# A four-layer attention and convolution kernel: fewer dummy products in the mask branch, the gated map's sums on VectorE, and two convolution steps moved

### What is the reference?

```python
h = _conv(h, w3, b3) * cm3 * s_mask
y = _hswish(_conv(jnp.concatenate([xh, xw], axis=2), w1, b1))   # row and column means of h
out = h * sigmoid(_conv(yh, wh, bh)) * sigmoid(_conv(yw, ww, bw)).T
return relu(out + identity)
```

### Which lines change?

The diff makes three edits. The constants SPIN_A to SPIN_E each lose one: 14 dummies for 19, which are 28 records for 38. The sums of images 1 to 3 move from GpSimd's list to VectorE's; `t3_first` becomes `add_gated(b)` for every image, each put right behind its column gate, and `max_self(0)` moves ahead of image 3's gates and sum. Steps 11 and 12 of the "cam" convolution are put ahead of `s_transpose(2)`; step 13 stays between it and `s_transpose(3)`. Semaphore `t3_first` goes; `t3_done` counts all four sums.

```diff
-SPIN_A, SPIN_B, SPIN_C, SPIN_D, SPIN_E = 3, 2, 2, 3, 9
+SPIN_A, SPIN_B, SPIN_C, SPIN_D, SPIN_E = 2, 1, 1, 2, 8
...
-            for b in range(1, B):
-                pool.wait_ge(ev["t2_done"], b + 1)
-                pool.wait_ge(ev["x1_done"], 4 * (b // 2 + 1))
-                nc.gpsimd.tensor_tensor(t3[:, b, :], t2[:, b, :, :].rearrange("p h w -> p (h w)"), x1[:, b, :],
-                                        ALU.add).then_inc(ev["t3_done"], 1)
...
-                act.wait_ge(ev["t3_done" if b else "t3_first"], max(b, 1))
+                act.wait_ge(ev["t3_done"], b + 1)
...
-            def t3_first(b):
-                dve.wait_ge(ev["t2_done"], 1)
-                dve.wait_ge(ev["x1_done"], 4)
-                nc.vector.tensor_tensor(t3[:, 0, :], t2[:, 0, :, :].rearrange("p h w -> p (h w)"), x1[:, 0, :],
-                                        ALU.add).then_inc(ev["t3_first"], 1)
+            def add_gated(b):
+                dve.wait_ge(ev["t2_done"], b + 1)
+                dve.wait_ge(ev["x1_done"], 4 * (b // 2 + 1))
+                nc.vector.tensor_tensor(t3[:, b, :], t2[:, b, :, :].rearrange("p h w -> p (h w)"), x1[:, b, :],
+                                        ALU.add).then_inc(ev["t3_done"], 1)
...
-            for step, b in ((gate_rows, 0), (gate_columns, 0), (t3_first, 0), (gate_rows, 1), (gate_columns, 1),
-                            (gate_rows, 2), (gate_columns, 2), (gate_rows, 3), (gate_columns, 3), (max_self, 0),
-                            (max_self, 1), (max_self, 2), (spread_self, 0), (add_self, 0), (max_self, 3),
+            for step, b in ((gate_rows, 0), (gate_columns, 0), (add_gated, 0), (gate_rows, 1), (gate_columns, 1),
+                            (add_gated, 1), (gate_rows, 2), (gate_columns, 2), (add_gated, 2), (max_self, 0),
+                            (gate_rows, 3), (gate_columns, 3), (add_gated, 3), (max_self, 1), (max_self, 2),
+                            (spread_self, 0), (add_self, 0), (max_self, 3),
...
-            cam(8, 11)
+            cam(8, 13)
             s_transpose(2)
-            cam(11, 14)
+            cam(13, 14)
             s_transpose(3)
```

More of the change, by code:

```diff
@@ L228, in build @@
             "h1_done cm1_done h2_parts h2_parts_sb h2_conv cm2_logit h2_done cm2_done h2_lines h2_pool cm3_logit "
-            "cm3_done line_mm yin_done y_mm y_step gate_mm gate_tanh h3_mm h3_scaled t1_done t2_done t3_done t3_first "
+            "cm3_done line_mm yin_done y_mm y_step gate_mm gate_tanh h3_mm h3_scaled t1_done t2_done t3_done "
             "x2_done "
```

### What does the profiler show before the change?

The page is one execution under the profiler, slowest core; times in us unless marked ns, Lnnn a source line. Parts: engine busy times, 40 slices in busy tenths (PEclk is TensorE's granted clock), DMA queues, the critical chain, the costliest instruction groups (busy, mean ns, idle before and its releaser), DMA issues.

```text
span 111.3 us, 2150 instructions
## 1 busy us (share of the span) xinstructions
PE 104.9 (94%) x767; PEld 88.9 (80%) x767; DVE 79.6 (71%) x248; ACT 51.9 (47%) x150; POOL 17.1 (15%) x28
## 2 busy tenths in 40 slices
PE   6999999999799999999999799998999999999991
PEld 6978888878588988999997466895799998677580
DVE  1749568478899986967986546678554796688871
ACT  5142495997341243240103402324885628769750
POOL 5005998000000000000000000005200003333000
PEclk9999999999999999999999999999999999999999
DMA  3999920000000000000000000000000000000112
GB/s 86 295 351 405 431 107 6 0 0 0 3 0 0 0 6 3 0 0 0 0 0 6 0 0 6 3 0 0 0 6 0 0 0 0 0 6 0 47 57 84
DMA packets 3321, 5.31 MB, mean 48 GB/s; under 512 B 496, under 2 KB 2928, under 8 KB 3184
## 3 DMA queue, kind: packets, MB, share of 16 engines
q1 hardware_dynamic: 3168, 5.18, 13.3%
q10 hardware_dynamic: 144, 0.01, 0.1%
HBM read 4.66 MB, written 0.52 MB: 47 GB/s over the span
## 4 chain that ended last, share of the span: by engine, by line
PE 48%; DVE 20%; issue 19%; ACT 8%; POOL 2%; POOLq 0%; DVEq 0%; ACTq 0%
PE psum L1027 9%; PE psum L1045 5%; PE psum L1375 4%; PE psum L1111 3%; PE psum L1367 3%; PE psum L1349 2%; PE psum L1420 2%; PE psum L1433 2%; DVE eo L664 2%; PE psum L1453 2%; PE psum L1189 2%; ACT prob L404 2%; PE psum L1357 2%; PE psum L1385 2%; PE psum L1403 2%
## 5 line engine op out<-in xcount | busy, mean ns | idle before, releaser
L355 POOL TENSOR_TENSOR att_s<-xc,x 128x256 f32<-128x256 f32 x3 | 2.4, 800 | 57.6 <-DVE xc L899 57.6
L1111 PE MATMUL psum<-spin 128*128 128x128 f32 x54 | 9.3, 330 | 1.0 <-DVE spin L588 1.0
L1111 PEld LDWEIGHTS psum<-spin 128*128 128x128 f32 x54 | 8.1, 232 | 1.4 <-DVE spin L588 1.0
L361 POOL TENSOR_SCALAR att_c<-x,gbv 128x256 f32<-128x256 f32 x4 | 3.8, 960 | 19.2 <-DVE x L948 19.2
L1027 PE MATMUL psum<-mixed_x,w_mix_cam 128*128 128x256 f32 x24 | 6.6, 384 | 0.0
L1027 PE MATMUL psum<-mixed_x,w_raw_cam 128*128 128x256 f32 x24 | 6.2, 379 | 0.0
L1045 PE MATMUL psum<-mixed_s,w_mix_out_s 128*128 128x128 f32 x48 | 6.0, 275 | 0.0
L1027 PE MATMUL psum<-mixed_x,w_raw_sam 128*128 128x256 f32 x24 | 6.0, 395 | 0.0
L1045 PEld LDWEIGHTS psum<-mixed_s,w_mix_out_s 128*128 128x128 f32 x48 | 5.8, 192 | 0.1
L1045 PE MATMUL psum<-mixed_c,w_mix_out_c 128*128 128x128 f32 x48 | 5.7, 275 | 0.0
L1045 PEld LDWEIGHTS psum<-mixed_c,w_mix_out_c 128*128 128x128 f32 x48 | 5.5, 192 | 0.0
(11 more groups left out here) (247 smaller groups left out, 267.7 us busy)
## 6 DMA issues: line engine op xcount, KB each, us to landing
par<-in_late SPq DMA_DIRECT2D x1, 1493.5 KB, 8.2
wide_x<-in_x SPq DMA_DIRECT2D x2, 288.0 KB, 4.0
w_raw_sam<-in_w_sam SPq DMA_DIRECT2D x3, 192.0 KB, 2.9
w_raw_cam<-in_w_cam SPq DMA_DIRECT2D x3, 192.0 KB, 5.2
w_raw_out_s<-in_w_out SPq DMA_DIRECT2D x3, 192.0 KB, 5.3
w_raw_out_c<-in_w_out SPq DMA_DIRECT2D x3, 192.0 KB, 5.1
out<-y SPq DMA_DIRECT2D x2, 128.0 KB, 1.7
out<-y SPq DMA_DIRECT2D x4, 64.0 KB, 1.5
```

The source lines that it names most:

```text
L355: nc.gpsimd.tensor_tensor(t3[:, b, :], t2[:, b, :, :].rearrange("p h w -> p (h w)"), x1[:, b, :], ALU.add).then_inc(ev["t3_done"], 1)
L361: nc.gpsimd.tensor_scalar(x3b[:, b, :], x3[:, b, :], gbv[:, 0:1], None, ALU.add).then_inc(ev["f_xb"], 1)
L1111: mm(bank[k][:, at:at + P], spin[:, :], spin[:, :], start=start, stop=True, skip_group_check=True)
```

### How fast was the old version?

| what | value |
|---|---|
| median of 3 runs | 113.11 us (112.94 to 113.22) |
| profiled execution | 113.16 us |
| its span, first to last instruction | 111.3 us |
| mean granted TensorE clock | 0.999 |
| TensorE busy | 104.9 us, 94% of the span |
| VectorE busy | 79.6 us, 71% |
| ScalarE busy | 51.9 us, 47% |
| GpSimd busy | 17.1 us, 15% |

### Did it help?

Change in run time: -0.96%.

| | before | after |
|---|---|---|
| median (8 runs each, one chip) | 113.12 us (112.89 to 113.33) | 111.99 us (111.38 to 112.54) |
| profiled execution, its span | 113.16, 111.3 | 111.99, 110.2 |
| mean granted TensorE clock | 0.999 | 0.999 |

The ratio of after to before is 0.9904, with a 95% interval of 0.9876 to 0.9932: faster by 1.13 us. The forecast was 112.1, in a range of 111.7 to 112.9.

A forecast was written before the change was run, and what follows sets the result against it. VectorE was taken to bound the convolution stage, and small handovers between TensorE, VectorE and ScalarE the mask branch. 0.26 + 0.61 + 0.22 = 1.09 us off 113.16 gave 112.1 us, range 111.7 to 112.9.

The forecast's parts named there:

- Convolution: Two steps ahead of image 2's transposes fill TensorE's hole; VectorE's join no longer waits for TensorE: -0.26 us.
- Dummies: Mask branch, one dummy product fewer in each of five groups: -0.61 us at image 0's ReLU, bounds 0.18 and 1.15.
- A: First dummy group, at the partial sums' product: 0.18 us late because of dummies; the cut gives a lead of 0.18.
- B: Second dummy group, at the pooled column's product: lead grows to 0.34 us, passed on through the third convolution's products.
- C: Third dummy group, at the line means' product: lead 0.51 us, taken as 0.49 for a possible weight-load delay.
- D: Fourth dummy group, at the gate's product: 0.12 us late; the cut brings the lead to 0.61.
- E: Last dummy group, before image 0's projection, which waits for the first ReLU: no gain, idle 0.13 us becomes 0.36.
- Sums: Gated map's sums all on VectorE: image 1's scores 0.88 us earlier, 0.83 kept, -0.22 us more than the dummies gave.
- The bound of +0.43: Slow end for moving the gated map's sums to VectorE: one sum's length falls on the path, +0.43 us.
- The clock: TensorE's granted clock in the mask branch stays at 1.00 with five dummy products fewer, so the cut costs nothing.
- The rival's price: Clock falls between partial sums and second attention product: one stretch costs 1.64 us, giving 113.7 us; chance 0.07.

The follow-up runs named there:

- conv_only: The kernel before with only the convolution edit, two steps put ahead of image 2's transposes: 112.69 us, ratio 0.9971.
- three_steps: The changed kernel with step 13 also put ahead of image 2's transposes, which then stand together with image 3's: 111.73 us.
- sums_max_late: The kernel before with the sums on VectorE but image 0's maximum left behind image 3's gates and sum: 113.09 us, ratio 1.0027.
- last_group_only: The changed kernel with the last group's eight dummy products kept and the six of the four groups before removed: 114.16 us.
- the three kernels: The changed kernel without all 14 dummies, without only the last group's eight, or without only the other six: 114.96, 114.25 and 114.16 us.

### Why was the prediction right?

All three mechanisms were as forecast; the sizes were 0.44 for 0.26, 0.54 for 0.61 and 0.15 for 0.22. These errors of +0.18, -0.07 and -0.07 nearly cancel, so the total came out better than its terms, which is luck.

**Convolution, right in kind, mis-sized: 0.44 for 0.26.** Two things were missed. The join starts at 29.79, not at 29.89, for one VectorE instruction straight behind another starts some 0.09 us before the record of the first ends (29.26 + 0.62 = 29.88). The forecast's rows had this overlap (74.63 + 0.43 = 75.06, and the next instruction at 74.97), and the forecast counted it for image 0's maximum (free at 77.02 for an end at 77.11), but not here. The bracketed 0.26 us of idle before counts from the end of that record, so taking the wait away gives 0.35. Most of the other 0.09 is TensorE's order behind the join: two convolution steps fewer stand between image 2's transposes and image 3's attention product, which starts 0.53 us earlier and now waits for ScalarE's turned copy, and the concepts' product that feeds the maximum starts 0.43 earlier. VectorE's pieces behind the join come 0.34 to 0.36 us earlier up to the last before the maximum (37.62 before, 37.28 after), and the maximum itself 0.41. Of this the forecast had said that TensorE's side moves by the same amount as the join. conv_only shows the 0.44 by itself, three_steps that no more is to be had this way.

**Dummies, 0.54 for 0.61.** Group by group, beyond the convolution's 0.44: A gave 0.17 (forecast 0.18), and its product now waits for VectorE as foreseen. B's lead at the line means was 0.26 for 0.34: the bound that the forecast named, VectorE's line sums, took part of it (0.18 us of idle to `lineh` at 69.88). From there the loss is passed on: C 0.42 for 0.49, D 0.53 for 0.61. E gave nothing, as said, and its idle is 0.35 us (forecast 0.36). C and D each won what the cut was worth at their place (0.16 and 0.11).

**Sums, 0.15 for 0.22.** Image 2's sum is done at 76.72. Its projection moved from 78.54 to 77.23, by 1.31 us in all, and the scores of image 1 from 79.08 to 77.83, by 1.25, held by the keys as forecast. But at the turn of image 0 the lead is 1.14 (80.00 before, 78.86 after). What ate 0.11 is a weight load: before, the keys were copied while TensorE was still at image 2's projection, so the scores' first load ran at 78.86, ahead of its product at 79.08, and the four products took 1.08 us. Now TensorE is there first, the load waits 0.30 us for the keys, starts with its product at 77.83, and the four take 1.19. A stands at 80.17 for 81.30, 1.13 earlier. The forecast took 0.05 off at this place and put it down to ScalarE. The load of before is this row of its timeline, TensorE's weight loads from 78 to 80 us:

```profile
78.86 0.87 PEld L1349 LDWEIGHTS psum<-keys,xc 128*128 128x128 f32 x4
```

The bound of +0.43, one sum's length on the path, is the case of sums_max_late: +0.59, the place of one VectorE instruction being the difference.

**The clock: the answer was right, the argument thin.** The granted clock stayed at 1.00 with 14 dummies, as the forecast had it. Its ground was that a thinner stretch, 60 to 62 us with 1.30 us busy of 2.00, kept its clock. last_group_only shows how little that proves: TensorE was busy there for 1.31 of 2.00 us from 67 to 69 and for 1.78 from 68 to 70, no less than in that stretch, and the clock fell at 70.8 all the same, with 0.41 us as the gap before the product at whose time it fell. So the answer was in part luck: for last_group_only the same argument would have been wrong. The Trainium skill ("TensorE: Matmul & The Clock Gate", section "A second HAM failure mode: psum-queue depth-cycling") says that frequent short idles between groups of products can bring the clock down. The trace agrees as far as the short gaps go; it shows one fall of 6.8 us (70.8 to 77.6), not a swing to and fro.

The rival's price was too low as well: 1.64 us for one stretch, worked out from the dummies alone. For one group of eight it holds: 3.78 us at a granted clock of 0.50 and 2.05 at 1.00, 1.73 more. The kernels show 2.1 to 3.0 from S to Y, because the half clock lasts on into the projections and scores of layer 2, 7 to 10 us in all. With that price the rival's time would have been 114.2 to 115.0; the three kernels lie at 114.16 to 114.96.

### What carries over to other kernels?

Read an edit by the stretch that it can change, between two marks that every version has, and sum the stretches: here three gains of 0.15 to 0.54 us could be told apart although single runs differ by a microsecond. Where products are there only to hold the clock, cut one from each group rather than a whole group, and look at the granted clock in windows after each cut; the last group taken away cost 2.09 us, four times what the five single ones gave. When work moves to another engine, move what stands behind it in that engine's list in the same step: the sums alone lost 0.59 us, the moved maximum alone gave 0.01, both together won 0.15.

### What did the hardware show beyond this?

- VectorE's column gate of image 2 took 0.76 us beside GpSimd's sum and 0.43 without it: here, taking work off GpSimd also shortened VectorE's.
- An engine's idle in brackets understated what a wait cost by 0.09 us on VectorE (0.26 us printed before the join, 0.35 won), the overlap that two of its instructions without a wait between them have.
- Up to 26 us the same code takes from 25.45 to 26.70 us; behind that, stretches repeat to a few hundredths. Nearly all of the spread between the traced runs is in the part with the loads.
- In one trace a ScalarE instruction started 0.32 us late with its last wait over (1.16 us after the join for 0.84), and with eight idle waits at the list's start it did not; the cause is open.
